# Gathers of a recommendation tower wait for a place in TensorE's work

## The diff under test

GpSimd gets more waits; nothing else is touched. At build time a function `within_reach` lays the kernel out on a scale of steps. A lookup chunk is 1 step (1.3 in the first supertile), a half lookup 5, a tile 23 (12 for the first two), a bank 2, a gather 3, a landing 5; lookups begin at step 15, gathers at 9. For each group of gathers it counts how many chunks and how many banks are done 24 steps (`LEAD`) before the group's own planned begin. Ahead of each group GpSimd waits until TensorE has signalled as many (`onehot_used`, `dot_done`), if that is more than at the group before. The wait for the buffer stays.

```diff
+FIRST_CHUNK, HALF_STEPS, TILE_STEPS, FIRST_TILE, BANK_STEPS, GATHER_STEPS = 1.3, 5, 23, 12, 2, 3
+FIRST_LOOKUP, FIRST_GATHER, LANDING, LEAD = 15, 9, 5, 24
...
+def within_reach():
+    begun, landed = {}, []
+    step = FIRST_GATHER
+    for k in range(NS * ST):
+        for f in range(NC if k // ST >= NHALF else NC - 1):
+            begun.setdefault((k, f // TG), step)
+            step += GATHER_STEPS
+        landed.append(step + LANDING)
+    chunks, banks = [], []
+    step = FIRST_LOOKUP
+    for n in range(NS):
+        for c in range(NCH):
+            step += 1 if n else FIRST_CHUNK
+            chunks.append(step)
+        for t in range(ST):
+            if n < NHALF and t % 2 == 0:
+                step += HALF_STEPS
+            step = max(step, landed[ST * n + t]) + (FIRST_TILE if n == 0 and t < 2 else TILE_STEPS)
+            banks += [step - BANK_STEPS * (NB_DOT - 1 - b) for b in range(NB_DOT)]
+    return {at: [sum(done <= begin - LEAD for done in of) for of in (chunks, banks)] for at, begin in begun.items()}
...
@@ -421,6 +450,8 @@
+            reach = within_reach()
+            chunks_done = banks_done = 0
             for k in range(NS * ST):
                 n, t = k // ST, k % ST
...
                     if f % TG == 0 and n0 >= 0 and g < groups(n0):
                         pool.wait_ge(transposed[t0], groups_through(n0, g))
+                    if f % TG == 0 and reach[k, g][0] > chunks_done:
+                        chunks_done = reach[k, g][0]
+                        pool.wait_ge(onehot_used, chunks_done)
+                    if f % TG == 0 and reach[k, g][1] > banks_done:
+                        banks_done = reach[k, g][1]
+                        pool.wait_ge(dot_done, banks_done)
                     pool.indirect_dma_start(
```

## What the kernel has to compute

```python
e = jnp.stack([tbl_0[ids[:, 0]], ..., tbl_26[ids[:, 26]]], axis=1)   # 2048 x 27 x 128
dot = jnp.einsum('bnd,bmd->bnm', e, e)
z = dot.reshape(2048, 27 * 27)[:, idx]                               # 351 pairs i < j
h = jnp.concatenate([z, dense_ctx], axis=1)                          # 2048 x 367
h = jnp.maximum(h @ W_top1 + b_top1, 0.0)                            # 512
h = jnp.maximum(h @ W_top2 + b_top2, 0.0)                            # 256
y = h @ W_top3                                                       # 1
```

## Where the time went without the edit

| | |
|---|---|
| runs, median (lowest to highest) | 646.14 us (642.51 to 646.27), 3 runs |
| the profiled execution | 642.85 us, its span 641.0 us |
| mean granted clock of TensorE | 0.787 of full |
| TensorE busy, matmuls | 404.4 us (63%) |
| VectorE busy | 215.7 us (34%) |
| ScalarE busy | 97.9 us (15%) |
| GpSimd busy | 260.6 us (41%) |
| moved by DMA | 45.23 MB, 71 GB/s in the mean |

### Profiler output for the unedited kernel

How to read it: one execution, slowest core, us unless ns; L and a number is a source line. 1 busy time by engine, 2 the same in 40 slices (tenths; PEclk the granted TensorE clock), 3 DMA queues, 4 the chain that set the end, 5 groups by cost and what they waited for, 6 DMA issues and landing times.

```text
span 641.0 us, 9183 instructions
## 1 busy us (share of the span) xinstructions
PE 404.4 (63%) x3768; PEld 341.8 (53%) x3768; DVE 215.7 (34%) x462; ACT 97.9 (15%) x190; POOL 260.6 (41%) x272
## 2 busy tenths in 40 slices
PE   5888315263739992819271999371808089955997
PEld 3667204152628891718161888261707078845996
DVE  6898003010109960301010797010101059801220
ACT  2442001010111210102020212010201012110322
POOL 6778763544540027363645001737273600072000
PEclk9899557585959996758685999666767579985999
DMA  8983313131414202223222230123232325010322
GB/s 224 248 213 93 82 49 69 49 81 38 97 37 91 61 13 53 55 67 62 61 62 60 49 103 8 50 44 86 39 84 45 77 34 114 9 50 23 59 48 36
DMA packets 71137, 45.23 MB, mean 71 GB/s; under 512 B 53100, under 2 KB 59628, under 8 KB 71096
## 3 DMA queue, kind: packets, MB, share of 16 engines
q1 hardware_dynamic: 60578, 25.80, 18.0%
q0 software_dynamic: 8448, 17.32, 10.7%
q10 hardware_dynamic: 2070, 1.53, 1.0%
HBM read 38.75 MB, written 5.87 MB: 70 GB/s over the span
## 4 chain that ended last, share of the span: by engine, by line
PE 54%; issue 33%; DVE 4%; another core or an unknown queue 3%; DMA 3%; SPq 1%; ACT 1%; ACTq 0%
PE ps_hot L710 12%; PE ps_hot L664 10%; PE ps_hot L666 9%; PE ps_h L723 6%; PE ps_dot L710 6%; PE ps_tr L692 5%; PE ps_h L745 3%; DVE onehot L478 3%; DMA dots<-in_tbl 2%; PE ps_h L766 2%; PE ps_hot L681 1%; PE ps_hot L682 1%; DVE table_lo L444 1%; DMA dots_scratch<-dots 1%
## 5 line engine op out<-in xcount | busy, mean ns | idle before, releaser
L434 POOL DMA_INDIRECT rows<-in_tbl,cold_ids x264 | 259.7, 984 | 320.6 <-PE ps_tr L692 237.9
L710 PE MATMUL ps_hot<-eT 128*54 128x54 f32 x1024 | 77.2, 261 | 214.7 <-issue 195.3
L710 PEld LDWEIGHTS ps_hot<-eT 128*54 128x54 f32 x1024 | 59.1, 171 | 232.5 <-issue 211.9
L478 DVE TENSOR_SCALAR onehot<-hot_ids,row_number 125x512 fp32r<-125x512 int32 x336 | 146.8, 485 | 4.7 <-PE ps_hot L666 2.6
L664 PE MATMUL ps_hot<-onehot,table_hi 125*128 125x512 f32 x336 | 134.2, 399 | 14.8 <-DVE onehot L478 10.9
L666 PE MATMUL ps_hot<-onehot,table_lo 125*128 125x512 f32 x336 | 132.9, 396 | 0.0
L231 DVE COPY dots<-ps_hot 128x432 f32<-128x432 f32 x16 | 9.7, 608 | 238.3 <-remote 131.7
L664 PEld LDWEIGHTS ps_hot<-onehot,table_hi 125*128 125x128 f32 x336 | 64.2, 191 | 33.1 <-issue 17.6
L666 PEld LDWEIGHTS ps_hot<-onehot,table_lo 125*128 125x128 f32 x336 | 64.2, 191 | 13.1
L494 DVE COPY eT<-ps_tr 128x512 f32<-128x512 f32 (+1 forms) x36 | 23.3, 648 | 111.6 <-remote 56.4
L723 PE MATMUL ps_h<-zT,w 128*128 128x128 f32 x360 | 50.6, 281 | 0.0
(11 more groups left out here) (39 smaller groups left out, 140.0 us busy)
## 6 DMA issues: line engine op xcount, KB each, us to landing
hot_ids<-in_hot_ids SPq DMA_DIRECT2D x40, 256.0 KB
dots_scratch<-dots SPq DMA_DIRECT2D x62, 87.8 KB
rows<-in_tbl,cold_ids POOLq DMA_INDIRECT x264
zT<-dots_scratch SPq DMA_DIRECT2D x47, 58.5 KB
w<-in_tbl SPq DMA_DIRECT2D x3, 448.0 KB
dots<-in_tbl SPq DMA_DIRECT2D x2, 560.0 KB
dots<-in_tbl SPq DMA_DIRECT2D x2, 448.0 KB
w<-in_tbl SPq DMA_DIRECT2D x1, 560.0 KB
```

What stands on the lines that cost most here:

```text
L434: pool.indirect_dma_start(out=rows[k % NR][:, f, :], out_offset=None, in_=x["cold"][f][:, :], in_offset=bass.IndirectOffsetOnAxis(ap=cold_ ...
L478: dve.tensor_scalar(onehot[:, c % NO, :], hot_ids[h % NI][0:CR, :], row, None, ALU.is_equal).then_inc(onehot_ready, 1)
L710: last = pe.matmul(banks[k][SC * c:SC * c + WN, WN * g:WN * g + WN], e.rearrange("d a b -> d (a b)"), e.rearrange("d a b -> d b a"), start ...
```

## Measured

Faster: a run takes 21.2% less time than it did.

The changed kernel takes **511.63 us** (median of 4 runs, 505.55 to 513.52), the kernel before 645.14 us on the same chip (4 runs). The ratio is 0.7876, with a 95% interval of 0.7801 to 0.7951; it is taken over the two faster executions, 505.55 and 510.09 us, since the other two, the profiled one of 513.18 us among them, lie more than 1.5% above the fastest. The forecast was 550 us, its range 505 to 590.

What follows compares the result with a forecast made beforehand. Gathers GpSimd issues beside TensorE's narrow float32 products were taken to slow them, 1.2 us each. Moving 80 into later lookups takes 96 us off 642.85, giving 547, in proportion 550 us; own range 530 to 585, widened to 505 to 590.

Steps and rivals of the forecast that it cites:

- rival (1): Lone groups of four gathers between tiles cost little, about 48 us more gained, 500 us in all; chance 0.12.
- the pieces: Gathers left in the tiles in short bursts: no gain from cutting bursts up, each still costs 1.2 us.
- forecast 80 (74 to 84): Gathers moved from tiles into lookups of supertiles 1 to 3: 80 at 1.2 us each, 96 us off.
- A burst cut in two costs the same.: Gathers in the tiles: splitting a burst saves nothing if the delay of slow time is equal at both ends.
- some 135: Gathers staying in the tiles, in bursts of 4 to 12, at the old 1.2 us each.
- Gathers in the lookups cost 0: Lookups beside moved gathers: taken as 0; upper bound 0.23 us each, 18 us over 80, kept for the range.
- gathers and lookups hardly disturb each other: First lookups, 28.00 to 57.90: 20 gathers, 111 matmuls in 29.90 us, TensorE busy 26.60; read as hardly any disturbance.
- First supertile's waits change nothing: Lookups of the first supertile: GpSimd is already behind TensorE's chunks, so cost and gain are 0.
- rows come in time: Gathers held back in tiles: tightest, tile 11's last, has 5.3 us against 4.1 needed; cost 0, else 2 us each.
- (2): TensorE falters in tiles from something other than gathers, wherever they stand; nothing gained, 646 us; chance 0.05.
- (3): Lookups of supertiles 1 to 3 falter too, 1.52 us a gather; 26 us more, 672 us; chance 0.05.
- (4): GpSimd falls behind beside the one-hots, half the moved gathers run over into the products; 598 us; chance 0.08.

Runs made afterwards that it cites:

- run 8: Not a follow-up run: in "8 to 9 gathers in one run 8 (tiles 4, 5)", a run is gathers issued in a row, and 8 is their cost in us.

## Afterwards

### Why the prediction was right, and where it was off

The sign, the place and the mechanism held: a gather beside products costs them about 1.2 us, GpSimd had 50 us to spare in each later lookup stretch, and the waits hold it back until then. The forecast of 550 us was 38 us too high. 511.63 lies outside the forecast's own 530 to 585; it is in the stated 505 to 590 only because that was widened to take in rival (1), and near its low end. Two terms that the sum had at nothing, the pieces and the lookups, were off in opposite directions, which brought the number nearer. By its steps:

- **82 gathers moved (84 under way); forecast 80 (74 to 84).** Right. At 1.2 us each they bring 98 us where the sum had 96; the run with the waits for chunks alone, 24 to 25 gathers in each lookup stretch, brings 90.
- **"A burst cut in two costs the same."** This step failed. It rested on the shift at both ends of one long burst (3 us and 4.1 us in the earlier trace rows), and took the shift for a constant. A group of four and one more gather cost 1.2 and 2.4 us (tiles 10, 14), two groups of four 5.4 (tile 9), 8 to 9 gathers in one run 8 (tiles 4, 5), 16 in a row and one 19 (tile 11). The sum kept "some 135" gathers left at 1.2 us; 148 were left, and the 98 of them in tiles 4 to 14 cost 0.79. With 98 us for the moved gathers, 48 of the 146 us that the tiles lost are left for this, and taking the waits for banks away gives back 44.
- **Gathers in the lookups cost 0; upper bound 0.23 us each, 18 us.** Measured 18.6 us for the 82, 0.23 each: the bound was the value. The step that read "gathers and lookups hardly disturb each other" out of the earlier trace rows was wrong in its reason: without the plan's pauses between the groups the lookups lose 1.0 to 1.1 us a gather, nearly as much as the tiles, which the run with the waits for banks alone shows.
- **First supertile's waits change nothing; rows come in time.** Its lookups kept their length within 2 us, as said, but its tiles lost 45 us, of which the prediction doesn't speak: 50 gathers stood there instead of 76, and those in pieces. The gathers moved into the later lookups came out of these tiles too. The change's waits cost TensorE little: no wait for rows stands among its long ones. The 4.1 us taken for a gather's landing were too much: in tile 12 of the kernel before the last packet of each of the 17 gathers has run 2.3 us after the gather began, at the latest.
- **The sum.** 98 for the gathers moved + 48 for the pieces + 2 at the start − 19 in the lookups is 129, and the span fell by 129.6. The 48 are a remainder; the 44 of the run without the waits for banks stand beside it.

What the profile was to show: lookups of 38 to 44 us, and 42.6 to 46.2 came; tiles of 17 to 24 us with 4 to 12 gathers, and 11.9 to 19.0 came; unexplained idle of 110 us, and it was 58.5. One mark of "wrong" that the prediction set itself, lookups longer by more than 5 us each, was met in part: two of the three stretches grew by 7 to 8 us, the other by 4.

The rivals: (1), short bursts are harmless, had 0.12 and came nearest in number (500 us); its reason holds in part, since a group of four costs 1 to 3 us and not the 4.8 of 1.2 us each, but is not harmless. (2) is dismissed. The rule of the Trainium skill behind it, in "SBUF — State Buffer", section "SBUF: two separate sides", that a DMA can't be slowed by compute nor compute by a DMA, agrees with the run on plain loads (DMA engines busy 0.72 of the time, tile 10.60 us) and does not carry over to an indirect gather, where the measured 30.4 us decides. (3) is true of a long run in the lookups (68 to 74 us, 1.0 to 1.1 us a gather where it reckoned 1.52) and false for the kernel as changed. (4) didn't occur: GpSimd kept up.

What stays open is what TensorE and an indirect gather share. Shown is that it is neither the bytes, nor the packets, nor the addresses, nor GpSimd's queue; that 17 gathers at 1.25 us slow TensorE to a third, at 1.55 less, and that at 1.77 they hardly do; that four at 1.25 do little. This would fit something that an indirect gather occupies for 1.5 us or more and that falls behind in a run of them, with TensorE's instructions behind it; that is argued, and no run here measures such a queue. The gathers' own transfers are not it: in tile 12 of the kernel before, the packets of the first and of the last of the 17 gathers alike begin 1.7 us after the gather and have all run by 2.3, so nothing piles up there. Nor do idle gaps make up all of the loss: of the 19.5 us of tile 12, 5.4 are matmuls that take longer (16.33 us busy against 10.90), at a granted clock of 0.67; how much of that is the clock isn't shown.

### What to carry to other kernels

Look for stretches in which TensorE has unexplained idle time and its signals arrive late, and lay the issue times of GpSimd's indirect gathers beside them: here they kept the DMA engines busy 0.14 of the time in a tile, and the kernel took 645 us with them and 383 with plain loads in their place. Keep such gathers in short groups with gaps, put them beside work that is not the bound, or replace them by plain loads where the addresses are known; a pause between gathers is a cheap first test of it. A stretch in which gathers look harmless proves it only for their pace there, so read the pace before you move more of them in.

### What was new of the hardware

- Indirect gathers issued by GpSimd every 1.25 us slow TensorE to a third (tile 10.6 to 30.4 us; a lookup chunk 0.45 to 3.5 us in the timeline of the waits for banks alone), though the profile names no buffer or semaphore for this idle time (195.3 us) and the gathers' packets come no later than at the start of a run. In the run of plain loads the same bytes cost nothing.
- An indirect gather takes GpSimd 0.93 to 0.94 us, whether for 64 rows or 128; a plain load of the same 64 KB takes it 0.53 us.
- Memsets on GpSimd stretch VectorE's one-hots: 606 and 607 ns in the median beside one or two of 128x256 after each gather, 528 beside two of 128x160, 486 beside gathers alone. The medians are of kernels whose gathers stand in all four lookups.
- TensorE's granted clock is lower in stretches with gaps: 0.67 in tile 12 before (busy 16.33 of 30.40 us), 0.82 in the same tile after (13.76 of 18.60), 1.00 in the tile of plain loads (10.60 of 10.60). Tile 14 after has 0.83 with hardly a gap (12.99 of 13.10), behind a tile 13 of 16.4 us with gaps.
